# Corner tables of two-pixel cells in place of four-pixel cells, in a deformable convolution block

## The edit

A cell now holds two pixels, its own and the one below (2 KB). An entry, still 4 KB, is two neighbouring cells of a row, and neighbouring entries overlap by one cell. Every pixel is stored twice instead of four times, by two stores for each half block instead of four. The tables get one more column and half the bytes. The order of the corners in an entry changes from row-major to column-major, and with it the order of the weights.

```diff
 SPAN = IMG + 3
-ENTRY = 4 * CMID
+COLS = SPAN + 1
+CELL = 2 * CMID
+ENTRY = 2 * CELL
...
-        tables = nc.dram_tensor("corner_tables", (2, SPAN, SPAN, ENTRY), F32).ap()
+        tables = nc.dram_tensor("corner_tables", (2, SPAN, COLS, CELL), F32).ap()
...
                     for r in (0, SPAN - 2):
...
-                        sp.dma_start(rows, zero[:, 0:2 * SPAN * ENTRY // P]).then_inc(border_zero, 16)
-                        sp.dma_start(tables[0, 2:SPAN - 2, r:r + 2, :], zero[0:SPAN - 4, 0:2 * ENTRY].rearrange(
-                            "p (c e) -> p c e", c=2)).then_inc(border_zero, 16)
+                        sp.dma_start(rows, zero[:, 0:2 * COLS * CELL // P]).then_inc(border_zero, 16)
+                    for q in (0, COLS - 2):
+                        sp.dma_start(tables[0, 2:SPAN - 2, q:q + 2].rearrange("r c e -> r (c e)"),
+                                     zero[0:SPAN - 4, 0:2 * CELL]).then_inc(border_zero, 16)
...
-                        for dx in range(2):
-                            corner = 2 * dy + dx
-                            sp.dma_start(rows[2 - dx:2 - dx + IMG, :, corner * CMID:(corner + 1) * CMID],
-                                         pixels[64 * half:64 * half + 64]).then_inc(table_stored, 16)
+                        sp.dma_start(rows[2:2 + IMG, :, dy * CMID:(dy + 1) * CMID],
+                                     pixels[64 * half:64 * half + 64]).then_inc(table_stored, 16)
...
-                    link(v.scalar_tensor_tensor(flat[:], yx(floor, 0), float(SPAN), yx(floor, 1), ALU.mult, ALU.add))
+                    link(v.scalar_tensor_tensor(flat[:], yx(floor, 0), float(COLS), yx(floor, 1), ALU.mult, ALU.add))
...
-                        dy, dx = corner // 2, corner % 2
+                        dx, dy = corner // 2, corner % 2
...
-        ROWS * (n % BPI), 2 * SPAN + 2 + SPAN * SPAN * (n // BPI % 2), n % BPI > 0]).astype(np.float32)
+        ROWS * (n % BPI), 2 * COLS + 2 + SPAN * COLS * (n // BPI % 2), n % BPI > 0]).astype(np.float32)
```

More of the change, by code:

```diff
@@ L273, in step @@
                 if "A" in on and low >= LAG_B:
-                    sp.wait_ge(table_stored, 128 * s)
+                    sp.wait_ge(table_stored, 64 * s)
                     sp.sem_inc(sp_waits, 1)
@@ L386, in _ @@
                 sp.wait_ge(out_stored[q], 16 * NB)
-            sp.wait_ge(table_stored, 128 * NB)
+            sp.wait_ge(table_stored, 64 * NB)
             sp.wait_ge(samples_stored, 16 * NB)
@@ L405, in step @@
                 pool.wait_ge(samples_loaded[par], 16 * (h // 2 + 1))
-                pool.wait_ge(table_stored, 128 * (h + BPI) if "A" in on else 128 * NB)
+                pool.wait_ge(table_stored, 64 * (h + BPI) if "A" in on else 64 * NB)
                 pool.sem_inc(pool_waits, 1)
@@ L698, in pixels_copy @@
                     if low >= 1:
-                        act.wait_ge(table_stored, 128 * s)
+                        act.wait_ge(table_stored, 64 * s)
                     nc.scalar.activation(pixels[:, 2 * half:2 * half + 2, :].rearrange("p t c -> p (t c)"),
```

## The computation

```python
y0 = jnp.floor(py); x0 = jnp.floor(px); y1 = y0 + 1.0; x1 = x0 + 1.0
wy1 = py - y0; wx1 = px - x0; wy0 = 1.0 - wy1; wx0 = 1.0 - wx1
...
val = gather(y0, x0) * (wy0 * wx0)[:, None] + gather(y0, x1) * (wy0 * wx1)[:, None] \
    + gather(y1, x0) * (wy1 * wx0)[:, None] + gather(y1, x1) * (wy1 * wx1)[:, None]
return jnp.einsum('nckhw,ock->nohw', val, w.reshape(w.shape[0], w.shape[1], K))
```

## Baseline

| what | value |
|---|---|
| time, median of 3 runs (lowest to highest) | 3182.59 us (3177.9 to 3191.78) |
| the profiled execution, first to last instruction | 3179.8 us; its own time is not listed apart from the three above |
| busy: TensorE, VectorE, ScalarE, GpSimd | 94%, 78%, 43%, 40% |
| DMA packets and bytes, mean rate | 307112, 924.75 MB, 291 GB/s |
| share of the 16 DMA engines' span: gathers (q0), SyncE's queue (q1), output stores (q10) | 54.2%, 25.1%, 5.2% |
| gather (4 KB an entry, 128 entries), from issue to landing | 6.2 us median, 4.2 to 18.3 |
| chain of waits: TensorE, DMA, VectorE, issue | 58%, 15%, 11%, 8% |

### One profiled run, no edit

The page is one execution under the profiler, slowest core; times in us unless marked ns, Lnnn a source line. Parts: engine busy times, 40 slices in busy tenths (PEclk is TensorE's granted clock), DMA queues, the critical chain, the costliest instruction groups (busy, mean ns, idle before and its releaser), DMA issues.

```text
span 3179.8 us, 44936 instructions
## 1 busy us (share of the span) xinstructions
PE 2983.4 (94%) x11296; PEld 1648.6 (52%) x11296; DVE 2489.5 (78%) x5765; ACT 1372.0 (43%) x2658; POOL 1260.6 (40%) x1160
## 2 busy tenths in 40 slices
PE   6876899999999999999999999999999999999998
PEld 3334555555555555555555555555555555555553
DVE  2117888888888888888888888878889888888882
ACT  1113444444444444444444444444445444444442
POOL 1005443444444344444344344434444444444430
PEclk9988999999999999999999999999999999999999
DMA  9888988888888888889888888888898888888872
GB/s 297 264 264 319 316 298 301 310 292 304 287 309 300 305 288 300 302 277 321 290 297 294 303 282 305 310 293 298 306 316 279 283 304 288 303 295 301 295 255 80
DMA packets 307112, 924.75 MB, mean 291 GB/s; under 512 B 34818, under 2 KB 108674, under 8 KB 298242
## 3 DMA queue, kind: packets, MB, share of 16 engines
q0 software_dynamic: 165888, 604.05, 54.2%
q1 hardware_dynamic: 122624, 251.85, 25.1%
q10 hardware_dynamic: 18432, 67.12, 5.2%
HBM read 747.92 MB, written 157.68 MB: 285 GB/s over the span
## 4 chain that ended last, share of the span: by engine, by line
PE 58%; DMA 15%; DVE 11%; issue 8%; POOL 3%; ACT 2%; SPq 2%; DVEq 0%; ACTq 0%; POOLq 0%
DMA corners<-corner_tables,samples_in 13%; PE psR L589 8%; PE psR L559 8%; DVE val L1037 7%; PE psD L539 6%; PE psD L540 6%; PE psD L541 6%; PE psA L451 6%; PE psV L520 6%; PE psA L487 4%; POOL corners L416 2%; PE psR L572 2%; PE psR L608 2%; DMA y<-in_x 2%; SPq L381 2%
## 5 line engine op out<-in xcount | busy, mean ns | idle before, releaser
L416 POOL DMA_INDIRECT corners<-corner_tables,samples_in x1152 | 1246.4, 1082 | 1815.5 <-DVE val L1037 1325.7
L1037 DVE SCALAR_TENSOR_TENSOR val<-corners,samples_in,val 128x256 f32<-128x256 f32 x3456 | 1427.5, 478 | 210.1 <-ACT val L738 188.9
L738 ACT ACTIVATE val<-corners,samples_in 128x256 f32<-128x256 f32 x1152 | 519.0, 503 | 356.3 <-DMA corners<-corner_tables,samples_in 349.6
L752 ACT ACTIVATE valT_hi<-psV 128x512 fp32r<-128x512 f32 x576 | 311.6, 592 | 801.2 <-PE psD L541 633.7
L559 PE MATMUL psR<-deformed,w_sb 128*128 128x512 f32 x1024 | 488.5, 621 | 51.0 <-DVE y L938 47.5
L539 PE MATMUL psD<-valT_hi,w_hi 128*128 128x512 f32 x1152 | 488.7, 424 | 0.7 <-DVE valT_lo L1047 0.7
L1047 DVE TENSOR_TENSOR valT_lo<-psV,valT_hi 128x512 fp32r<-128x512 f32 x576 | 369.9, 683 | 146.3 <-ACT valT_hi L752 145.5
L540 PE MATMUL psD<-valT_hi,w_lo 128*128 128x512 f32 x1152 | 459.0, 398 | 0.0
L541 PE MATMUL psD<-valT_lo,w_hi 128*128 128x512 f32 x1152 | 458.5, 398 | 0.0
L520 PEld LDWEIGHTS psV<-const_sb,val 128*128 128x128 f32 x2304 | 268.8, 144 | 235.0 <-issue 119.0
L520 PE MATMUL psV<-const_sb,val 128*128 128x128 f32 x2304 | 316.2, 280 | 70.4 <-DVE valT_lo L1047 65.0
(11 more groups left out here) (84 smaller groups left out, 2048.4 us busy)
## 6 DMA issues: line engine op xcount, KB each, us to landing
corner_tables<-x_sb SPq DMA_DIRECT2D x256, 256.0 KB
y<-in_x SPq DMA_DIRECT2D x128, 512.0 KB, 7.5
out<-y ACTq DMA_DIRECT2D x128, 512.0 KB, 6.7
x_sb<-in_x SPq DMA_DIRECT2D x48, 1024.0 KB, 9.0
corners<-corner_tables,samples_in POOLq DMA_INDIRECT x1152, 6.2
corner_tables<-corners SPq DMA_DIRECT2D x8, 2244.5 KB, 14.1
ga<-ga SPq DMA_DIRECT2D x64, 264.0 KB, 5.7
y<-in_x SPq DMA_DIRECT2D x8, 2048.0 KB, 11.1
```

The costliest lines, as they stand in the source:

```text
L416: nc.gpsimd.indirect_dma_start(corners[:, slot, :], None, table, bass.IndirectOffsetOnAxis(ap=index[:, TAPS * t + k:TAPS * t + k + 1], axi ...
L738: nc.scalar.activation(val[:, (bpar + k) % 2, tile, :], corners[:, n % GS, 0:CMID], ACT.Copy, scale=samples_in[:, bpar, w:w + 1]).then_inc ...
L752: nc.scalar.activation(valT_hi[:, m, :], psV[m][:], ACT.Copy).then_inc(valT_ready, 1)
L1037: nc.vector.scalar_tensor_tensor(acc, corners[:, n % GS, corner * CMID:(corner + 1) * CMID], samples_in[:, bpar, w:w + 1], acc, ALU.mult, ...
```

## Timing with the edit

Run time went down by 1.2%.

The change takes the kernel from 3182.81 us to 3143.88 us (medians of four runs each; ratio 0.9878, 95% interval 0.9857 to 0.9899). That is 39 us, or 1.2%, faster. The profiled execution's span is 3141.7 us; before it was 3179.8.

What follows compares the result with a forecast made beforehand. The prediction took TensorE to set the end, with transfers and their issue holding it back early on. It took 28 us (start) and 30 us (middle) off 3183 us, for about 3125 us, range 3070 to 3172 us.

Steps and rivals of the forecast that it cites:

- four stores fewer bring the input load about 5 us sooner: Start: SyncE takes 1.3 us to issue a store; four fewer ahead of the next block's load bring it about 5 us sooner.
- the load also lands faster: Start: the input load, which took 10.9 us among stores and clearings, lands faster; no size given.
- 4 us on each of seven steps, 28 us: Start: steps of about 26 us, mostly filled by TensorE's own work, each lose 4 us; seven give about 28 us.
- a gather of 13.1 us met the stores: Middle: a gather that meets the stores took 13.1 us, against a median of 6.2.
- half the stores shorten such waits: Middle: half the stores should shorten the waits of gathers that meet stores by some 3 us.
- a third of the middle's idle time, 30 us: Middle: of some 90 us of TensorE idle time, a third, about 30 us, was counted as gained.
- The sum: Middle: about 21 us in 600 are idle, taken as some 90 us over the 24 steps with stores.
- entries that overlap might become two transfers, the way to slower: Gathers: each row becomes two 2 KB transfers, or slower ones, for about 3250 us; chance of slower 0.11.
- The mechanism of the start: Start: fewer stores ahead of the input load bring it sooner and shorten seven steps, about 28 us in all.
- that of the middle: Middle: half the stores shorten the waits of gathers that meet them, about 30 us in all.

## Review

### Why the prediction was right in time, and where its terms were off

The main cause: in the first eight steps, before any gather, SyncE issues a block's table stores and then the next block's input load, and TensorE waits for that load. With half as many store bytes ahead of it, the load was issued about 5.3 us sooner in a step, and a step fell from 24.8 to 20.5 us in the mean, 30.3 us over seven steps. The first gather, which ends this start, waits for the eighth block's own stores; half of them brought another 5.6 us, and it came at 190.9 us in place of 226.8. With as many stores as before put back in those eight steps alone the kernel took 3177.5 us and its first gather came at 227.5 us; with the load merely issued ahead of all the old stores, in the kernel before, it took 3153.1 us, and its first gather came at 195.5 us.

- That four stores fewer bring the input load about 5 us sooner: right; the stores' issue went from 8.74 to 3.44 us. It is the bytes ahead of the load, though, more than the number of issues: the same bytes in eight issues kept SyncE 3.3 us longer and left the first gather at 191.7 us.
- That the load also lands faster: small. Its median from issue to landing went from 11.1 to 10.2 us. The halved clearings alone gave nothing there: with them, and the stores back, the first gather came as late as before.
- 4 us on each of seven steps, 28 us: near, for those steps gave 30.3 us. Two things weren't counted. One is the wait of the first gather for the last stores of the start, 5.6 us. The other is that the time gained is not idle time alone: of the 34.6 us between the same two points of the work 25.8 us were idle time of TensorE, and 8.8 us busy time, as the same matmuls ran at a mean granted clock of 0.97 in place of 0.90. From 80 to 160 us, where TensorE no longer stood still for the load, the granted clock was 1.00, its full 2.4 GHz, against a mean of 0.93 before.
- That a gather of 13.1 us met the stores, that half the stores shorten such waits, and that a third of the middle's idle time, 30 us, goes with them: this step failed. Some 2 us came, from the first gather to the end (2953.0 to 2950.8 us), and with the stores doubled again in the middle alone the time was 3144.4 us against 3143.9. (The sum was off besides: stores come every 93 us in the middle, so 24 steps hold about 77 us of idle time by the row that was read, not 90.) The gather that was read did not meet the stores. SyncE's timeline of the kernel before shows the stores of that step over 50 us earlier and input loads right at it; the gather was issued at 1055.83 us:

```profile
993.92 9.05 SPq L381 DMA_DIRECT2D corner_tables<-x_sb  x8
...
1049.74 2.53 SPq L308 DMA_DIRECT2D y<-in_x  x2
1056.29 0.33 SPq L362 DMA_DIRECT2D x_sb<-in_x  x1
```

  After the change the gather at the same place of a step, in the chain of waits (start us, us, what), took as long, and the chain still runs through it:

```profile
1019.09 13.18 DMA corners<-corner_tables,samples_in
```

- That entries that overlap might become two transfers, the way to slower: they didn't; the gathers' packets are 165888 in both.

So 58 us were forecast, 28 at the start and 30 in the middle, and 39 came, about 36 at the start and about 2 in the middle (by the profiled executions, which differ by 38). The mechanism of the start was right and that of the middle was not. That the time lies in the range is no support for the second: the range was 102 us wide, and 28 us alone, 3155 us, lay in it too.

The Trainium skill, in DMA: Bandwidth & Descriptors, section Queues, rings and completion order, says that descriptors of one queue are consumed in ring order on each DMA engine. The traces here fit it but don't test it by itself: the same load, in the same queue, with the same bytes around it, kept TensorE waiting 23.7 us behind the stores and not at all ahead of them, but ahead of them it was also issued sooner.

Left open: the changed kernel with the old number of stores in the first eight steps is still 4.8 us faster than before (0.9983, 0.9971 to 0.9996), though its first gather is as late. What gives these few us isn't settled; the halved stores of the middle alone measured half a microsecond, with an uncertainty of about 6 us.

### What to carry to other kernels

When a load that the main engine needs stands behind bulk stores in one queue, look at the order before the volume: here moving the load ahead of the stores won 29 us with the DMA engines 98% busy, and halving the stores won 39. Before a saving is booked on a long transfer, read in the issuing queue's timeline what else was in flight at that moment; a queue's share averaged over the span doesn't tell it. And a wait of a helper engine that shrinks is worth only what the limiting engine's own wait shrinks by: here 3 of 14 us.

### What the runs showed of the hardware

SyncE's issue time for the same 256 KB store isn't fixed: in the step read store by store, 0.60 to 0.80 us for the first three, 1.2 to 1.3 us from the fourth in a row. Cut into 128 KB, eight took 6.75 us, 0.84 us each with the gaps. Gathers of 4 KB entries that overlap by half, at a pitch of 2 KB, ran as separate entries do, within 2% of the packets' time. And ending TensorE's short stalls paid twice: 25.8 us of idle time, and 8.8 us of busy time for the same 380 matmuls, with the mean granted clock at 0.97 in place of 0.90. The mean over a stretch with idle time in it doesn't give the busy time by itself: with the load issued ahead of the old stores the 380 matmuls took 138.0 us, less than after the change (141.2 us), at a mean of 0.95.
